# Chunk 2's gate products moved within the attention stage, and the last turns of the feed-forward weights split between two engines

### What is the reference?

```python
xn = layernorm(x)
q, k, v = silu(conv4(xn @ Wq)), silu(conv4(xn @ Wk)), silu(conv4(xn @ Wv))   # 6 heads, 64/64/128
beta = sigmoid(xn @ Wb); g = -exp(A_log) * softplus(xn @ Wa + dt_bias)
o = gated_delta_rule(l2norm(q) * 64**-0.5, l2norm(k), v, g, beta)            # a recurrence over tokens
gate = xn @ Wg
attn = (rmsnorm(o) * norm_weight * silu(gate)) @ Wo
gate_w, up_w, down_w = (spline_reconstruct(cp) for cp in (gate_cp, up_cp, down_cp))  # cubic splines
ffn = (silu(xn @ gate_w.T) * (xn @ up_w.T)) @ down_w.T                        # 2048 inner features
return x + attn + ffn
```

### What does the change do?

The first gate product of chunk 2 goes from the start of `solve` to the place right after the last V block, ahead of the first V transpose. Its second one goes from step k = 3 of `solve` to step k = 6, the last. ScalarE's readings of both move accordingly, and so does the order of the two banks' ring. In the first tile of `feed`, the transposes of turn 3 go from step 5 to step 4, ScalarE's high parts are taken in steps 5 and 6, VectorE's low parts in step 6, and the copies of the low parts of turns 2 and 3 to the other half go from VectorE to ScalarE, in steps 4 and 7.

```diff
--- before.py
+++ after.py
@@ -172,7 +172,7 @@
     ring += [("blk", n) for n in range(NQK)] + gates[:2] + [("ktr", c) for c in range(NCH)]
     for n in range(NV):
         ring += [("blk", NQK + n)] + (gates[n:n + 1] if n in (2, 3) else [])
-    ring += [("vtr", 0), ("vtr", 1), gates[4], ("vtr", 2), ("vtr", 3), gates[5], ("vtr", 4), ("vtr", 5)] + gates[6:]
+    ring += [gates[4], ("vtr", 0), ("vtr", 1), ("vtr", 2), ("vtr", 3), ("vtr", 4), ("vtr", 5)] + gates[5:]
     order += [(i % 2, u) for i, u in enumerate(ring)] + [(6, ("sums",)), (4, ("ab",))]
     for c in range(NCH):
         order += [(2, ("D", c, 0)), (3, ("D", c, 1))] + [(4 + p, ("KQ", c, p)) for p in range(len(KQ_HEADS))]
@@ -779,12 +779,11 @@
 
             def solve(s):
 
-                gate_products(s, 2, 0)
                 pe.wait_ge(t32_step, s.val(T32_STEPS, T32_STEPS - 1))
                 for k in range(NCH + 3):
                     if k in (1, 3):
                         crossed(s, k)
-                    if k == 3:
+                    if k == NCH + 2:
                         gate_products(s, 2, 1)
                     if 1 <= k < NV - 2:
                         v_transposes(s, k + 1)
@@ -848,7 +847,7 @@
             def down_weights(s, c):
 
                 following = At(None, s.idx() + 1)
-                before = {0: [(("vtr", NV - 1), s), (("gate", NCH - 1, 0), s)], 1: [(("gate", NCH - 1, h), s) for h in range(2)]}
+                before = {0: [(("gate", NCH - 2, 1), s), (("gate", NCH - 1, 0), s)], 1: [(("gate", NCH - 1, h), s) for h in range(2)]}
                 for u, at in before.get(c, [(("ln", t), following) for t in range(2 * c - 4, 2 * c - 2)] if s.idx() < nst - 1 else []):
                     ready(pe, u, at)
                 downs.polynomial(pe, NCH * s.idx() + c, SCRATCH)
@@ -946,6 +945,7 @@
                         block_products(s, NQK + n)
                     if n in (2, 3):
                         gate_products(s, 1, n - 2)
+                gate_products(s, 2, 0)
                 v_transposes(s, 0)
                 if before is not None:
                     ready(pe, ("KQ", NCH - 1, LATE_BANK - 4), s)
@@ -1580,14 +1580,13 @@
                         silu(s, NQK + n - 1)
                     if n in (1, 2):
                         gates(s, 1, n - 1)
+                    if n == NV - 2:
+                        gates(s, 2, 0)
                 v_tokens(s, 0)
                 v_tokens(s, 1)
                 place_inverses(s)
                 silu(s, NBLK - 1)
-                gates(s, 2, 0)
                 for c in range(NCH):
-                    if c == 2:
-                        gates(s, 2, 1)
                     if c < NCH - 1:
                         v_tokens(s, c + 2)
                     u = ("X2", c)
@@ -1596,6 +1595,7 @@
                     sc.activation(X2s[BOTTOM, c % 2, :, :], ps[BOTTOM, 0:64 * NH].rearrange("p (h c) -> p h c", h=NH),
                                   ACT.Copy).then_inc(d, 1)
                 v_tokens(s, NV - 1)
+                gates(s, 2, 1)
 
             def q_state(s, c):
                 for hf in range(2):
@@ -2074,7 +2074,7 @@
                     n = i + ahead(s)
                     if HB <= n + HB < NP:
                         start.features(pe, s, HB + n, pf[n % 2])
-                    if s.first() and i == 5:
+                    if s.first() and i == 4:
                         pe.wait_ge(start.turned_hi, 6)
                         pe.wait_ge(start.turned_lo, 6)
                         start.turn(pe, TURNS - 1, pd[0])
@@ -2114,8 +2114,14 @@
                     gated(s, i)
                     if i >= 1:
                         inter_hi(s, i - 1)
+                    if s.first() and i == 4:
+                        start.turned_low_other(act, TURNS - 2)
+                    if s.first() and i == 5:
+                        start.turned_high_own(act, TURNS - 1, pd[0])
                     if s.first() and i == 6:
-                        start.turned_high(act, TURNS - 1, pd[0])
+                        start.turned_high_other(act, TURNS - 1)
+                    if s.first() and i == 7:
+                        start.turned_low_other(act, TURNS - 1)
                 inter_hi(s, IB - 1)
 
             for s in range(nst):
@@ -2156,11 +2162,11 @@
                     if i >= 1 and n < HB:
                         start.feature_lo(dve, s, HB + n, pf[n % 2])
                     if s.first() and i == 3:
-                        start.turned_low(dve, TURNS - 2, start.late_turn)
+                        start.turned_low_own(dve, TURNS - 2, start.late_turn)
                     if following is not None and 6 <= n < 6 + HB:
                         start.feature_lo(dve, following, n - 6, pf[n % 2])
-                    if s.first() and i == 7:
-                        start.turned_low(dve, TURNS - 1, pd[0])
+                    if s.first() and i == 6:
+                        start.turned_low_own(dve, TURNS - 1, pd[0])
                 inter_lo(s, IB - 1)
                 if before is not None:
                     finish(before, NCH - 1)
@@ -2488,24 +2494,40 @@
         return ps[self.HALVES[e][0], :].rearrange("p (k r) -> p k r", r=128)
 
     def turned_high(self, act, n, ps):
+        self.turned_high_own(act, n, ps)
+        self.turned_high_other(act, n)
+
+    def turned_high_own(self, act, n, ps):
         act.wait_ge(self.turned_made, n + 1)
         for e, (own, other) in enumerate(self.HALVES):
             self.nc.scalar.activation(self.turned(self.c_hi, n, e, own), self.turned_from(ps, e), ACT.Copy,
                                       scale=W_SCALE).then_inc(self.turned_hi, 1)
+
+    def turned_high_other(self, act, n):
         for e, (own, other) in enumerate(self.HALVES):
             act.wait_ge(self.turned_hi, 2 * n + e + 1)
             self.nc.scalar.activation(self.turned(self.c_hi, n, e, other), self.turned(self.c_hi, n, e, own),
                                       ACT.Copy).then_inc(self.hi_copied, 1)
 
     def turned_low(self, dve, n, ps):
+        self.turned_low_own(dve, n, ps)
+        v = self.nc.vector
+        for e, (own, other) in enumerate(self.HALVES):
+            dve.wait_ge(self.turned_lo, 2 * n + e + 1)
+            v.tensor_copy(self.turned(self.c_lo, n, e, other), self.turned(self.c_lo, n, e, own)).then_inc(self.lo_copied, 1)
+
+    def turned_low_other(self, act, n):
+        for e, (own, other) in enumerate(self.HALVES):
+            act.wait_ge(self.turned_lo, 2 * n + e + 1)
+            self.nc.scalar.activation(self.turned(self.c_lo, n, e, other), self.turned(self.c_lo, n, e, own),
+                                      ACT.Copy).then_inc(self.lo_copied, 1)
+
+    def turned_low_own(self, dve, n, ps):
         v = self.nc.vector
         for e, (own, other) in enumerate(self.HALVES):
             dve.wait_ge(self.turned_hi, 2 * n + e + 1)
             v.scalar_tensor_tensor(out=self.turned(self.c_lo, n, e, own), in0=self.turned_from(ps, e), scalar=W_SCALE,
                                    in1=self.turned(self.c_hi, n, e, own), op0=ALU.mult, op1=ALU.subtract).then_inc(self.turned_lo, 1)
-        for e, (own, other) in enumerate(self.HALVES):
-            dve.wait_ge(self.turned_lo, 2 * n + e + 1)
-            v.tensor_copy(self.turned(self.c_lo, n, e, other), self.turned(self.c_lo, n, e, own)).then_inc(self.lo_copied, 1)
 
 
 class Zone:
```

### Where does the old version spend its time?

How to read it: one execution, slowest core, us unless ns; L and a number is a source line. 1 busy time by engine, 2 the same in 40 slices (tenths; PEclk the granted TensorE clock), 3 DMA queues, 4 the chain that set the end, 5 groups by cost and what they waited for, 6 DMA issues and landing times. The chain is left out here.

```text
span 826.9 us, 15481 instructions
## 1 busy us (share of the span) xinstructions
PE 756.8 (92%) x5688; PEld 447.1 (54%) x5688; DVE 577.3 (70%) x1411; ACT 475.4 (57%) x1090; POOL 358.1 (43%) x393
## 2 busy tenths in 40 slices
PE   2989598998989999989999998999699999999998
PEld 1455276756647766647675656765244444444443
DVE  5799968868996869997878997668864454444400
ACT  3768646655785765795676696759643333333300
POOL 5158877655893643695564686123420000000000
PEclk9989879998999999999999999999999999999999
DMA  7420131330003021003022001077842422222111
GB/s 212 137 89 17 51 67 44 105 83 9 29 13 115 33 96 60 26 0 126 11 103 77 27 0 37 22 230 179 192 155 74 128 63 64 77 64 64 39 52 38
DMA packets 51760, 62.20 MB, mean 75 GB/s; under 512 B 14023, under 2 KB 36924, under 8 KB 51686
## 3 DMA queue, kind: packets, MB, share of 16 engines
q1 hardware_dynamic: 45078, 44.45, 18.4%
q0 software_dynamic: 4224, 13.11, 5.3%
q10 hardware_dynamic: 2384, 3.67, 1.3%
HBM read 33.69 MB, written 19.73 MB: 65 GB/s over the span
## 5 line engine op out<-in xcount | busy, mean ns | idle before, releaser
L670 PE MATMUL bank<-x_parts,w 128*128 128x512 f16 x576 | 135.6, 382 | 1.9 <-DVE x_parts L1048 1.5
L2133 DVE TENSOR_TENSOR hh<-sg,pu 128x512 f32<-128x512 f32 x64 | 43.9, 687 | 90.4 <-ACT sg L2101 88.1
L670 PEld LDWEIGHTS bank<-x_parts,w 128*128 128x128 f16 x576 | 59.1, 105 | 62.9 <-issue 5.1
L2013 POOL DMA_DIRECT2D yr<-y_attn x16 | 8.8, 552 | 190.3 <-DMA out<-yr 190.2
L670 PE MATMUL bank<-w,x_parts 128*128 128x384 f16 x384 | 77.1, 340 | 15.2 <-ACT V L1486 15.2
L2101 ACT ACTIVATE sg<-pg 128x512 f32<-128x512 f32 x64 | 38.0, 593 | 65.6 <-PE pg L2048 65.6
L670 PEld LDWEIGHTS bank<-w,x_parts 128*128 128x128 f16 x384 | 38.1, 111 | 38.1 <-ACT V L1486 16.2
L1091 DVE SCALAR_TENSOR_TENSOR cv<-raw,taps,cv 128x512 f32<-128x512 f32 x72 | 57.3, 846 | 0.6
L1706 POOL TENSOR_TENSOR rn<-t,mhalf 128x6 f32<-128x6 f32 x16 | 22.7, 1422 | 66.1 <-DVE t L1277 66.1
L1189 DVE TENSOR_TENSOR bank<-bank,inv 128x60 f32<-128x60 f32 (+32 forms) x184 | 47.1, 285 | 2.2
L2061 PE MATMUL pd<-dw,it 128*128 128x512 f16 x128 | 48.5, 379 | 0.0
(11 more groups left out here) (308 smaller groups left out, 2046.1 us busy)
## 6 DMA issues: line engine op xcount, KB each, us to landing
xr<-in_x SPq DMA_DIRECT2D x16, 256.0 KB, 2.7
y_attn<-xr SPq DMA_DIRECT2D x16, 256.0 KB, 3.6
down_rows<-inv SPq DMA_DIRECT2D x8, 512.0 KB, 4.2
yr<-y_attn POOLq DMA_DIRECT2D x16, 256.0 KB, 2.9
out<-yr SPq DMA_DIRECT2D x16, 256.0 KB, 2.3
xb<-in_x SPq DMA_DIRECT2D x3, 1024.0 KB, 5.8
xn_hi<-x_parts POOLq DMA_DIRECT2D x4, 512.0 KB
xn_lo<-x_parts POOLq DMA_DIRECT2D x4, 512.0 KB
```

The lines of the kernel that those rows point to most:

```text
L670: ins = nc.tensor.matmul(out, a, b, start=first and i == 0, stop=last and i == 2)
L2133: v.tensor_tensor(hh[:, i % 2, :], sg[:, i % 2, :], pu[i % 2][:], ALU.mult).then_inc(h_ready, 1)
```

### What were the times without the change?

| | before |
|---|---|
| median of three runs | 829.59 us |
| profiled execution, its own time | 828.77 us |
| profiled execution, span | 826.9 us |
| TensorE (PE) busy | 756.8 us (92%) |
| VectorE (DVE) busy | 577.3 us (70%) |
| ScalarE (ACT) busy | 475.4 us (57%) |
| GpSimd (POOL) busy | 358.1 us (43%) |
| TensorE at L670, waits for ACT V L1486 | 15.2 us in 4 waits, the longest 5.3 us |
| TensorE at L2047, wait for DVE w L2508 | 4.2 us, once |

### What did the forecast say?

VectorE was taken to set the pace for most of the assembly. 0.7 us for each of four tiles (2.8 us) plus 1.7 us in feed made 4.5 us, from 829.6 to 825.1 us, range 821.8 to 829.0 us.

### Faster or slower?

Run time went up by 1.6%.

| | before | changed |
|---|---|---|
| median | 831.67 us (10 executions) | 843.27 us (10 executions) |
| lowest and highest | 825.75 and 847.84 us | 842.41 and 844.33 us |
| ratio to before | | 1.0161 (95% interval 1.0141 to 1.0182) |
| span of the profiled execution | 826.9 us | 841.2 us |
| mean granted TensorE clock in it | 0.977 | 0.951 |

Four of the ten executions of the kernel before lie at 847 us and the other six at 825.75 to 832.95 us; the ratio leaves those four out. The spread matters here: in the longer executions, too, the clock falls in more tiles, as one of the experiments shows.

What follows compares the result with a forecast made beforehand.

Steps and rivals of the forecast that it cites:

- The first gate: Ahead of the assembly: taking chunk 2's first gate product forward gives about 0.2 us per tile, not its 5.4 us.
- The second gate: Assembly: without it in step 3, products come about 1.9 us earlier; step 6 pays back about 1.45 us; net 0.45 us.
- the rest of the hole: TensorE's 3.29 us V-read wait plus 2.12 us gate in tile 3: beyond about 0.2 us it stays, in another place.
- Feed: Feed's first tile: both turns' copies leave VectorE, turn 3 starts a step earlier; last copy about 1.7 us earlier, 1.7 us gained.
- that hold: Feed: turn 3's transposes hold TensorE before step 5 until turn 2's low parts are there; no separate size given.
- The way to the slow side that was named: ScalarE limits feed's steps 4 to 8 (2 us), lower clock costs 1 us a tile, no net step-3 gain: about 835 us.

### Why was the prediction wrong?

The forecast was 825.1 us, 4.5 us faster; the measured median is 843.27 us, slower than the kernel before.

**Main cause.** Moving chunk 2's first gate product out of the gap ahead of the assembly leaves TensorE two waits (1.16 and 1.71 us in the third tile) with only 1.5 us of 32x32 products and one set of transposes between them. Behind them the granted clock is at 0.50, the lower level, for 17.1, 17.1 and 13.7 us in tiles 2 to 4, through most of the assembly. The stretch from VectorE's last transpose to the recurrence grew from 15.0, 14.8 and 14.8 us to 19.3, 20.4 and 18.9 us in tiles 2 to 4, and by 1.0 us in tile 1: 15.0 us in all, against 14.3 us between the spans. The proof is the changed kernel with unused matmuls in both waits: the clock stayed up in tiles 1, 2 and 4 through the assembly, and the median was 827.41 us, 15.9 us less with more work done. With the first gate's move alone, ten executions took 838.33 to 840.89 us (median 839.55), where 25 of the kernel before, taken beside them, went from 828.7 to 848.23 us (median 838.65): that move takes the short executions away. The second gate's place and feed's new order together add the other 3.7 us; of that, 2.7 us lie in the assembly of the profiled executions, where the clock was at half for 10.2 us a tile with the second gate in step 3 and for 13.7 to 17.1 us with it in the last step.

**The first gate: "about 0.2 us per tile; the rest of the hole stays, in another place".** This is the step that failed. The dependency reading was right: VectorE evicted the first crossed products 0.55 us after its transpose where it had been 0.76 us. What failed is that the rest of the hole was counted as costing nothing, because TensorE seemed to be off the path there. The hole cost 4.2 to 5.6 us in each of tiles 2 to 4: at the lower clock the same twelve 64x64 products took 1.54 us where they had taken 0.91 us.

**The second gate: 1.9 us gained at step 3, 1.45 us paid back at step 6.** These make 0.45 us, and with the 0.2 us of the first gate 0.65 us, which the forecast rounded up to 0.7 us a tile. At full clock the new order was worth a little more: where the clock stayed up, it took 13.7 to 13.9 us from the last transpose to the recurrence where the order before took 14.8 to 15.0, so about 1.0 us per tile for both gates. With unused matmuls put into both kernels the changed order is 4.4 us faster (827.41 against 831.78 us), but in the profiled pair the clock fell in different tiles, so that difference is not the order's alone. In the kernel as it was written this gain was outweighed in every tile. The gate in the last step took 2.12 us in tiles 1 and 2, where the clock was back just ahead of it, and 3.10 and 2.48 us in tiles 3 and 4.

**Feed: 1.7 us from a last copy that much earlier.** It was nothing. From VectorE's first product to its tenth it is 22.1 us in both kernels, and the last copy ends 19.2 us after that first product, where it was 19.1 us. The wait behind the copy did shrink, from 4.17 to 1.65 us, but turn 3's transposes, one step earlier, held TensorE for 3.20 us until turn 2's low parts were there, where that wait had been 1.40 us. Shorter ones of 0.73, 1.12 and 0.70 us stand where there had been one of 1.92 us. TensorE's longer waits in the 23 us from VectorE's first product on sum to 7.5 us before and 7.4 us now. The prediction named that hold and did not give it a number.

**The way to the slow side that was named** had the right mechanism, the clock brought down by longer idleness before the assembly, at a fifth of its price: 1 us a tile, where it was 4.2 to 5.6 us in tiles 2 to 4. The profile had a price for a lower clock. In the kernel before the first tile's gate product took 4.02 us and the second tile's 3.52 us behind waits of 5.30 and 3.33 us, against 2.12 us in the third, behind 3.29 us. Two of four gates stood at the edge already.

**The level of before.** The trace before was one of its short executions: over 25 more it went from 828.7 to 848.23 us, with a mean clock from 0.979 down to 0.949. With only feed changed, so with the same attention code, an execution with three fallen tiles took 19.6, 21.8 and 21.8 us for them, where the profile before has 15.0, 14.8 and 14.8: 18.6 us, about the whole spread of 19.5 us. Its third tile's first gate took 4.02 us behind a wait of 3.30 us; in the profile before it took 2.12 us behind one of 3.29 us. Against the median of those 25, 838.65 us, the changed kernel's 843.27 us, measured at another time, is 4.6 us more. So the clock falls in some executions of the kernel before and not in others; the changed kernel's ten lie within 1.9 us, with a mean clock of 0.945 to 0.951, so in it the clock falls each time. The Trainium skill, page "TensorE: Matmul & The Clock Gate", section "Part 1: The HAM clock gate", says that a monitor of TensorE's recent activity sets the clock to one of two levels. This trace agrees: its stretches are at 1.00 or at 0.50. By the same section the monitor's windows run freely, not in step with the kernel; that would let the same code fall in one execution and not in the next, but no run here shows it to be the reason.

### What carries over to other kernels?

Before moving a wide product out of a gap "because the gap is not on the path", read the granted clock of the stretch behind it and the idle rows on both sides: in a stretch of small products a wide one may be what keeps the clock up. If independent wide work is to be spread over such a stretch, it belongs into its waits first. What is left over was better early where the clock had fallen (10.2 us at half clock against 13.7 to 17.1), and better at the end where it stayed up (1.0 us a tile less, for both gates). If there is no such work, unused matmuls in the waits can pay: here 15.9 us against the changed kernel, though only 0.4% (interval 0.1 to 0.7%) against the shorter executions of the kernel before. And a kernel whose times spread by 2% with the mean clock has such an edge already, so one short trace is not its level.

### What was unexpected of the hardware?

TensorE counted as busy for 15.96 of 16 us, in 32x32 and 64x64 products and transposes at half clock, did not get the clock back in the third tile of the changed kernel; it returned at 397.2 us, during the twelve products of 384 columns of the last step. With only the first gate moved it returned at 388.2 us, at the end of the same products in step 3. But wide products were neither needed nor enough. In the second tile of the changed kernel the clock was back at 260.7 us, behind 64x64 products and ahead of the first wide one (two windows, then the product's row):

```profile
256.00:260.00 4.00, 4.00 (x71) 3.49 (x71) 2.15 (x5) 2.08 (x6) 1.41 (x3) 0.50 0.34 125
260.00:264.00 4.00, 4.00 (x48) 2.90 (x48) 0.63 (x2) 2.11 (x6) 3.77 (x4) 0.92 0.00 0
...
260.92 2.12 PE L670 MATMUL bank<-w,x_parts 128*128 128x384 f16 x12
```

And in the kernel with only feed changed, the third tile's first gate took 4.02 us from 376.48 us on, at half clock, and the clock stayed there until 392.5 us. No single wait before the fall was long either: 1.16 and 1.71 us in the changed kernel's third tile, where the kernel before kept its clock behind one of 3.29 us followed by a wide product. In the changed kernel with one gap filled, waits of 1.03 and 1.01 us before the same product stood in a tile that kept its clock and in one that lost it.
